# An attention kernel whose maximum units run 22 units ahead of the exponents in place of 24

## The chip, the cores and the metric

The kernel runs on one core of one Trainium2 chip. The metric is the device time of one execution in microseconds (us). The kernel before takes 745.16 us, the median of three runs (744.57 to 745.41).

## The reference

The input x has 4 batch rows of 1024 tokens with 128 features. One layer is computed in float32:

```python
q, k, v = proj(Wq, bq), proj(Wk, bk), proj(Wv, bv)          # 16 heads of 8 features
scores = einsum('bqhd,bkhd->bhqk', q, k) / sqrt(8) - slopes[head] * key_position
attn = softmax(scores)
out = einsum('bhqk,bkhd->bqhd', attn, v) @ Wo.T + bo
x = layernorm(x + out)
x = layernorm(x + linear(mxfp4_quantise(x), mxfp4_quantise(weight)) + bias)
```

The softmax needs the maximum of each query's 1024 scores before its exponents can be taken.

## The kernel before

**Two passes over the scores.** Work is cut into 32 halves: 4 batch rows, and in each 8 halves (4 slots of 4 heads, each with 2 halves of 512 queries). A half has 16 units, `PAIRS` in the code. The scores are computed twice. In the maximum pass a unit is 128 queries of one head against all 1024 keys: TensorE writes two PSUM banks of 128x512 (L545, in `max_half`) and VectorE reduces them to one column of negated maxima (L996, in `take_pair`). In the exponent pass the scores are turned the other way, keys on the partitions: a unit is two tiles of 128 keys by 512 queries (L582, in `exp_half`), each exponentiated by ScalarE out of one of three ring banks (L949). TensorE then multiplies the exponents with the values (L598, in `weigh_values`, mostly every second unit).

**The shift.** The exponent pass gets the maximum as two extra rows of the query operand, so that the matmul itself subtracts it. These rows take a trip. When the 16 maxima of a half are there, GpSimd splits them into two bf16 parts (L1323 and L1326). VectorE transposes them (L1004, in `shift_turn`). SyncE stores them to memory (L373), waits until the store has landed, and loads them into the rows of `q_stack` by two DMAs (L379, all in `place_shift`). TensorE waits for the two loads (`shift_loaded`) at unit 0 of each half. In the code of `batch_row` on TensorE that wait stands ahead of the maximum matmuls of the same unit, so nothing behind it in TensorE's queue can go.

**The lead.** `LEAD` is the number of units by which the maximum pass runs ahead. The first `LEAD` maximum units come before any exponent and have a form of their own: three matmuls (L726 to L728), a relu on ScalarE (L938) and a custom operation on VectorE (L1218), with four bank pairs. From then on, at exponent unit k of half h, TensorE issues the maximum matmuls of unit 16h + k + `LEAD`, its exponent matmuls interleaved with them, and VectorE takes that maximum. A maximum's matmuls wait until the unit two before it is taken (`max_taken`, two bank pairs). With a lead of 24 the last maximum of the next half is taken at k = 7, and `shift_turn` stands at k = `SHIFT_AT` + 2 = 10. The first half's shift is turned in the lead itself, after its 18th unit; that place is a number of its own.

**The rest.** While row b is in its exponents, the projections of row b+1 and the tail of row b-1 (output projection, layer norms, quantisation, linear layer) run between the units at fixed places; TensorE's own turns are at k = 6 and 12. In the last row the maxima end `LEAD` units before the exponents, and from `OUT_FROM` on the banks that they leave free widen the exponents' ring from three banks to six. All orders are written out in the code; each engine works through its own in order.

Of the kernel before, what the change touches and what calls it, by code (L numbers as in the profile page):

```python
# [19 lines left out]
HALVES = 2 * SLOTS  # L20
TOTAL_HALVES = B * HALVES
PAIRS = 16
LEAD = PAIRS + 8
PARTS = 4
SHIFT_AT = 2 * PAIRS - LEAD
TERMS = [(0, 0), (0, 1), (0, 2), (1, 0), (1, 1), (2, 0)]
# [106 lines left out]

OUT_FROM = TURN_AT[B - 1, HALVES - 2, "exp", 2 * (2 * PAIRS - LEAD)]
OUT_BANKS = 6
# [17 lines left out]
def ahead(h, k):  # L153

    n = h * PAIRS + k + LEAD
    return n // PAIRS, n % PAIRS
# [7 lines left out]
def layer(nc, x, Wq, bq, Wk, bk, Wv, bv, Wo, bo, Wf, bf_, dw, da, bias_rows, one_rows, ident_f, ident_b, spread,  # L164
# [8 lines left out]
    with ctx:  # L173
# [145 lines left out]
        def _(sp):  # L319
# [68 lines left out]
            def load_residual(r, b, tiles):  # L388
                if not (isinstance(r, int) and r == 0):
                    if isinstance(r, int):  # L390
                        sp.wait_ge(tail_g, g_tail(r - 1, "residual2"))
                    else:


                        sp.wait_ge(max_taken, (r + 1) * (HALVES * PAIRS) + LEAD)
                a, z = tiles
# [139 lines left out]
        def _(pe):  # L536
# [13 lines left out]
            def wait_bank(turn):  # L550

                if TURN_AT[turn] < 3:
                    pe.wait_ge(max_taken, LEAD)
                    return
# [163 lines left out]
            def lead_max(m):  # L718

                h, k = divmod(m, PAIRS)  # L720
                head, q0 = max_head(k), (h % 2) * HALF + k // HPS * 128
                rows, hp = slice(head % 2 * TILE, head % 2 * TILE + BIAS_END), head // 2
                queries, (first, second) = q_stack[rows, 0, hp, q0:q0 + 128], (lead_slot(m)[:, n, :] for n in range(2))
                if m >= 4:
                    pe.wait_ge(max_taken, m - 3)
                nc.tensor.matmul(first, queries, k_stack[rows, 0, hp, 0:512], start=True, stop=True)  # L726
                nc.tensor.matmul(second, queries, k_stack[rows, 0, hp, 512:1024], start=True, stop=False)  # L727
                nc.tensor.matmul(second, queries, k_minus[rows, hp, :], start=False, stop=True).then_inc(lead_ready, 1)  # L728
# [33 lines left out]
            pe.wait_ge(k_negated[1], 1)  # L762
            for m in range(2, LEAD):
                lead_max(m)
# [810 lines left out]
```

## Time and profile before

| What | Value |
| --- | --- |
| Median of the runs | 745.16 us |
| Profiled execution, own time | 742.62 us |
| Its span, first to last instruction | 740.8 us |
| VectorE busy | 658.5 us (89%) |
| TensorE busy | 675.1 us (91%) |
| ScalarE busy | 597.7 us (81%) |
| GpSimd busy | 194.6 us (26%) |
| Maximum reductions L996 on VectorE | 488 of 1216 ns, 577.6 us |
| Exponents L949 on ScalarE | 1024 of 607 ns, 534.1 us busy |
| Shift transposes, stores, loads | 32, 32 and 64 |

A busy share is the time in which an engine executed at least one instruction. Matmuls are pipelined, so TensorE at 91% need not be at its peak. What an engine waited for is read from its idle times and what ended them.

### The profile page before, as it was taken

How to read it: one execution, taken by the hardware profiler on the slowest of the kernel's cores; microseconds unless marked ns; L12 is line 12 of the kernel's file. 1: busy time of each engine (PE TensorE's matmuls, PEld its weight loads, DVE VectorE, ACT ScalarE, POOL GpSimd, SP SyncE). 2: the span in 40 equal slices, each digit the busy share in tenths (PEclk: the TensorE clock that was granted, in tenths of full speed). 3: DMA queues.
4: the chain of work that ended last, by engine and by line, in shares of the span. 5: the costliest groups of instructions: out<-in, count | busy, mean ns of one | idle time of the engine just before them, and what ended most of it. 6: DMA issues, size and time to landing. Idle time of an engine off the chain costs nothing.

```text
span 740.8 us, 12441 instructions
## 1 busy us (share of the span) xinstructions
PE 675.1 (91%) x4501; PEld 166.2 (22%) x4501; DVE 658.5 (89%) x824; ACT 597.7 (81%) x1144; POOL 194.6 (26%) x350
## 2 busy tenths in 40 slices
PE   8989999999999999999899999999899998899831
PEld 4322212221122221222222221222211121122120
DVE  5288999999999999999999999999999999996387
ACT  4478888888888888888888888898888888889900
POOL 2400120311002415450142414450142113330513
PEclk9558999999999999999999999999999999999965
DMA  2740003332041103342061103342051100000401
GB/s 69 184 113 2 16 16 100 100 93 67 16 115 51 30 16 101 101 101 58 16 143 51 31 17 100 101 100 59 17 115 52 44 2 17 16 16 16 121 21 29
DMA packets 39512, 45.13 MB, mean 61 GB/s; under 512 B 7950, under 2 KB 22421, under 8 KB 39452
## 3 DMA queue, kind: packets, MB, share of 16 engines
q1 hardware_dynamic: 38444, 44.02, 22.3%
q8 instruction: 35, 0.57, 0.3%
q10 hardware_dynamic: 1008, 0.33, 0.2%
q14 instruction: 25, 0.20, 0.1%
HBM read 21.60 MB, written 22.74 MB: 60 GB/s over the span
## 4 chain that ended last, share of the span: by engine, by line
PE 47%; DVE 45%; issue 4%; DMA 2%; ACT 1%; POOL 1%; POOLq 0%; SPq 0%; DVEq 0%; ACTq 0%
DVE neg_max L996 37%; PE psum L545 18%; PE psum L598 16%; PE psum L582 4%; DVE stats L1042 1%; PE psum L615 1%; PE psum L634 1%; ACT probs L949 1%; DVE denom L1015 1%; PE psum L726 1%; PE psum L694 1%; PE psum L727 1%; PE psum L654 1%; DMA denom<-head_outputs 1%; DVE amax L1065 1%
## 5 line engine op out<-in xcount | busy, mean ns | idle before, releaser
L996 DVE TENSOR_REDUCE neg_max<-psum 128x1 f32<-128x1024 f32 x488 | 577.6, 1216 | 32.7 <-PE psum L545 27.9
L949 ACT ACTIVATE probs<-psum 128x512 f32<-128x512 f32 x1024 | 534.1, 607 | 78.4 <-PE psum L582 78.1
L582 PE MATMUL psum<-q_stack,k_stack 53*128 53x512 bf16 x1024 | 331.6, 386 | 2.2
L545 PE MATMUL psum<-k_stack,q_stack 51*128 51x512 bf16 x976 | 290.2, 384 | 30.7 <-DVE neg_max L996 16.7
L598 PE MATMUL psum<-probs,v_stage 128*32 128x512 f32 x2048 | 273.4, 606 | 1.0 <-ACT probs L949 0.8
L545 PEld LDWEIGHTS psum<-k_stack,q_stack 51*128 51x128 bf16 x976 | 56.1, 94 | 340.8 <-DVE neg_max L996 268.2
L1323 POOL TENSOR_TENSOR shift_parts<-neg_max,zeros 128x16 bf16<-128x16 f32 x32 | 7.1, 222 | 389.0 <-DVE neg_max L996 372.4
L582 PEld LDWEIGHTS psum<-q_stack,k_stack 53*128 53x128 bf16 x1024 | 71.6, 93 | 85.1 <-ACT probs L949 80.1
L598 PEld LDWEIGHTS psum<-probs,v_stage 128*32 128x32 f32 x2048 | 40.4, 108 | 70.9 <-issue 56.6
L1350 POOL TENSOR_TENSOR v_stage<-v_full,bias_all 128x32 f32<-128x32 f32 x128 | 27.3, 254 | 5.8 <-DVE k_parts L1206 5.8
L867 ACT ACTIVATE rest<-psum 128x1024 bf16<-128x1024 bf16 (+2 forms) x6 | 4.5, 742 | 25.2 <-PE psum L645 25.2
L889 ACT ACTIVATE heads_sb<-psum 128x512 f32<-128x512 f32 x32 | 19.1, 597 | 4.8 <-PE psum L598 4.1
L1218 DVE CUSTOM_DVE_ANT_0 probs<-psum,probs 128x512 f32<-128x512 f32 x24 | 16.0, 691 | 7.3 <-ACT probs L938 6.3
L1042 DVE BATCH_NORM_STATS2 stats<-res 128x6 f32<-128x128 f32 x64 | 14.6, 280 | 7.4 <-POOL res L1376 7.3
L645 PE MATMUL psum<-idb,rest 128*128 128x128 bf16 x32 | 3.3, 241 | 19.4 <-DVE rest L1155 19.4
L615 PE MATMUL psum<-xT,wT 128*128 128x512 f32 x32 | 17.2, 634 | 0.6 <-DVE wT L1178 0.6
L938 ACT ACTIVATE probs<-psum 128x512 f32<-128x512 f32 x24 | 14.2, 597 | 3.1 <-PE psum L728 2.7
L1015 DVE RECIPROCAL denom<-denom 128x256 f32<-128x256 f32 (+1 forms) x3 | 6.8, 2282 | 10.0 <-DMA denom<-head_outputs 10.0
L1388 POOL TENSOR_TENSOR rstd<-var_eps,minus_half 128x8 f32<-128x8 f32 (+2 forms) x12 | 14.8, 1230 | 0.9
L727 PE MATMUL psum<-k_stack,q_stack 51*128 51x512 bf16 x24 | 14.9, 631 | 0.0
L728 PE MATMUL psum<-k_minus,q_stack 51*128 51x512 bf16 x24 | 14.9, 631 | 0.0
L726 PE MATMUL psum<-k_stack,q_stack 51*128 51x512 bf16 x24 | 14.4, 604 | 0.0
(133 smaller groups left out, 351.3 us busy)
## 6 DMA issues: line engine op xcount, KB each, us to landing
head_outputs<-heads_sb SPq DMA_DIRECT2D x32, 256.0 KB, 2.0
q_stack<-query_rows SPq DMA_DIRECT2D x30, 192.0 KB, 4.6
k_stack<-key_rows_scratch SPq DMA_DIRECT2D x30, 192.0 KB, 5.4
query_rows<-q_parts SPq DMA_DIRECT2D x18, 256.0 KB
key_rows_scratch<-k_parts SPq DMA_DIRECT2D x18, 256.0 KB
x_res<-in_x SPq DMA_DIRECT2D x4, 512.0 KB, 7.2
x_in<-in_x SPq DMA_DIRECT2D x3, 512.0 KB, 4.3
numer<-head_outputs SPq DMA_DIRECT2D x3, 512.0 KB, 4.7
```

The lines of the kernel that those rows point to most:

```text
L545: mm = nc.tensor.matmul(max_slot(k)[:, kh, :], q_stack[rows, slot, head // 2, q0:q0 + 128], k_stack[rows, slot, head // 2, kh * 512:(kh + ...
L582: nc.tensor.matmul(ring(b, h, "exp", 2 * k + n), k_stack[rows, slot, head // 2, kt * 128:(kt + 1) * 128], q_stack[rows, slot, head // 2, q ...
L598: mm = nc.tensor.matmul(head_sum[32 * head:32 * head + VW, :], v_stage[:, slot, kt, head, :], probs[:, HPS * (kt // 2) + head, kt % 2, :], ...
L615: nc.tensor.matmul(dst, wT[:, w, :], xT[:, n * 512:(n + 1) * 512], start=True, stop=True)\
L726: nc.tensor.matmul(first, queries, k_stack[rows, 0, hp, 0:512], start=True, stop=True)
L727: nc.tensor.matmul(second, queries, k_stack[rows, 0, hp, 512:1024], start=True, stop=False)
L889: nc.scalar.activation(heads_sb[:, h % 2, :], head_sum, ACT.Identity).then_inc(heads_copied, 1)
L949: nc.scalar.activation(probs[:, k, n, :], ring(b, h, "exp", 2 * k + n), ACT.Exp)\
L996: nc.vector.tensor_reduce(neg_max[:, h % 2, column:column + 1], max_slot(k), op=ALU.max, axis=AX.XY, negate=True).then_inc(max_taken, 1)
L1042: last = nc.vector.bn_stats(stats[:, t, :], res[:, t, :])
L1218: nc.vector.tensor_tensor_reduce(out=probs[:, m % PAIRS, 1, :], in0=lead_slot(m)[:, 0, :], in1=lead_excess(m), scale=-1.0, scalar=FLOAT_MA ...
L1350: last = nc.gpsimd.tensor_tensor(v_stage[:, slot, t, :, 0:HD], v_full[:, t, cols].rearrange("p (h d) -> p h d", d=HD), bias_all[:, 0, cols ...
```

## The change

One constant changes. Three things follow from it, since the code works them out of it: the number of units in the lead; the unit at which VectorE turns the next half's shift, k = 10 before and k = 12 now (`SHIFT_AT` is 8 before and 10 now); and the place from which the exponents' ring has six banks, k = 8 of the last row's seventh half before and k = 10 now.

```diff
 PAIRS = 16
-LEAD = PAIRS + 8
+LEAD = PAIRS + 6
 PARTS = 4
 SHIFT_AT = 2 * PAIRS - LEAD
```

**VectorE, from the end of the lead on.** L1218 is a maximum of the lead (each has a second row that writes its column), L996 a maximum of the main part, L1004 the turn of a shift. Before:

```order
L1218 ISA neg_max 128x1
L996 TENSOR_REDUCE neg_max<-psum 128x1 x11
L1004 STREAM_TRANSPOSE shift_turned<-shift_parts 128x32
L996 TENSOR_REDUCE neg_max<-psum 128x1 x16
L1004 STREAM_TRANSPOSE shift_turned<-shift_parts 128x32
```

After:

```order
L1218 ISA neg_max 128x1
L996 TENSOR_REDUCE neg_max<-psum 128x1 x13
L1004 STREAM_TRANSPOSE shift_turned<-shift_parts 128x32
L996 TENSOR_REDUCE neg_max<-psum 128x1 x16
L1004 STREAM_TRANSPOSE shift_turned<-shift_parts 128x32
```

Eleven maxima of a half stand ahead of the turn before, thirteen now; so five stand behind it, up to the half's end, before, and three now.

**TensorE, at the end of the lead**, as a difference with the semaphores that a row waits for (L726 to L728 are one lead unit, L545 the first maximum of the main part, L582 the first exponent matmul):

```order
 L728 MATMUL psum<-k_minus,q_stack 128x512
-L726 MATMUL psum<-k_stack,q_stack 128x512 [waits max_taken]
-L727 MATMUL psum<-k_stack,q_stack 128x512
-L728 MATMUL psum<-k_minus,q_stack 128x512
-L726 MATMUL psum<-k_stack,q_stack 128x512 [waits max_taken]
-L727 MATMUL psum<-k_stack,q_stack 128x512
-L728 MATMUL psum<-k_minus,q_stack 128x512
 L545 MATMUL psum<-k_stack,q_stack 128x512 [waits max_taken,shift_loaded0]
```

Two lead units go, and the row behind them waits for the shift as before.

**TensorE, where the maxima end** in the last row (L598 are the value matmuls), as a difference:

```order
 L582 MATMUL psum<-q_stack,k_stack 128x512
 L598 MATMUL psum<-probs,v_stage 32x512 x4
-L582 MATMUL psum<-q_stack,k_stack 128x512 x4
+L545 MATMUL psum<-k_stack,q_stack 128x512
+L582 MATMUL psum<-q_stack,k_stack 128x512
+L545 MATMUL psum<-k_stack,q_stack 128x512
```

The maxima of two units more stand between the exponents. GpSimd's and SyncE's rows stand in the same order as before.

## Rows read from the trace of the kernel before

**Rows 1.** The page: busy shares, and TensorE's clock in 40 slices.

```profile
PE 675.1 (91%) x4501; PEld 166.2 (22%) x4501; DVE 658.5 (89%) x824; ACT 597.7 (81%) x1144; POOL 194.6 (26%) x350
...
PEclk9558999999999999999999999999999999999965
```

**Rows 2.** Waits: engine and line, what it waited for, us, times, longest.

```profile
DVE neg_max L996 <- PE psum L545: 27.9, 78, 1.6
```

**Rows 3.** Timeline (start, us, engine, line, tiles, count, idle before), first shift.

```profile
44.91 0.21 DVE L1004 STREAM_TRANSPOSE shift_turned<-shift_parts 128x32 bf16<-128x32 bf16 x1
...
47.12 1.30 SPq L379 DMA_DIRECT2D q_stack<-shift_scratch  x2
...
49.18 0.08 DVE L1218 DVE_READ_ACCUMULATOR2_ANT neg_max<- 128x1 f32 x1
...
49.78 0.60 PE L545 MATMUL psum<-k_stack,q_stack 51*128 51x512 bf16 x1 [1.88 <-DMA q_stack<-shift_scratch]
...
50.84 1.23 DVE L996 TENSOR_REDUCE neg_max<-psum 128x1 f32<-128x1024 f32 x1 [1.58 <-PE psum L545]
```

**Rows 4.** Timeline of a half without extra work, from its turn on.

```profile
187.18 0.20 DVE L1004 STREAM_TRANSPOSE shift_turned<-shift_parts 128x32 bf16<-128x32 bf16 x1
...
189.37 1.24 SPq L379 DMA_DIRECT2D q_stack<-shift_scratch  x2
...
191.59 1.07 PE L598 MATMUL psum<-probs,v_stage 128*32 128x512 f32 x8
192.59 0.39 PE L545 MATMUL psum<-k_stack,q_stack 51*128 51x512 bf16 x1
...
193.23 1.23 DVE L996 TENSOR_REDUCE neg_max<-psum 128x1 f32<-128x1024 f32 x1
```

**Rows 5.** VectorE: a turn and the two maxima behind it.

```profile
662.52 0.20 DVE L1004 STREAM_TRANSPOSE shift_turned<-shift_parts 128x32 bf16<-128x32 bf16 x1
662.65 2.36 DVE L996 TENSOR_REDUCE neg_max<-psum 128x1 f32<-128x1024 f32 x2
```

**Rows 6.** VectorE: turns, and the next half's first maximum, in other halves.

```profile
86.58 0.20 DVE L1004 STREAM_TRANSPOSE shift_turned<-shift_parts 128x32 bf16<-128x32 bf16 x1
...
93.36 1.23 DVE L996 TENSOR_REDUCE neg_max<-psum 128x1 f32<-128x1024 f32 x1
...
226.42 0.20 DVE L1004 STREAM_TRANSPOSE shift_turned<-shift_parts 128x32 bf16<-128x32 bf16 x1
...
233.69 1.16 DVE L996 TENSOR_REDUCE neg_max<-psum 128x1 f32<-128x1024 f32 x1
...
352.32 0.20 DVE L1004 STREAM_TRANSPOSE shift_turned<-shift_parts 128x32 bf16<-128x32 bf16 x1
...
358.86 1.23 DVE L996 TENSOR_REDUCE neg_max<-psum 128x1 f32<-128x1024 f32 x1
```

**Rows 7.** Around the last maxima: VectorE, ScalarE, TensorE.

```profile
675.96 2.54 DVE L996 TENSOR_REDUCE neg_max<-psum 128x1 f32<-128x1024 f32 x2 [0.23 <-PE psum L545]
679.13 0.21 DVE L1004 STREAM_TRANSPOSE shift_turned<-shift_parts 128x32 bf16<-128x32 bf16 x1 [0.63 <-POOL shift_parts L1326]
...
678.63 5.00 ACT L949 ACTIVATE probs<-psum 128x512 f32<-128x512 f32 x10 [0.23 <-PE psum L582]
...
685.90 0.60 PE L582 MATMUL psum<-q_stack,k_stack 53*128 53x512 bf16 x2
```

**Rows 8.** GpSimd's first operation behind a layer norm, and VectorE's behind the same.

```profile
293.00 1.04 POOL L1334 CAST k_parts<-k_full 128x1024 bf16<-128x1024 f32 x1
...
296.59 0.68 DVE L1065 TENSOR_REDUCE amax<-q_full 128x16 f32<-128x512 f32 x1
```

**Rows 9.** TensorE: value matmuls at the low clock, and an idle time.

```profile
56.57 1.94 PE L598 MATMUL psum<-probs,v_stage 128*32 128x512 f32 x8
...
300.18 0.39 PE L545 MATMUL psum<-k_stack,q_stack 51*128 51x512 bf16 x1 [1.10 <-DVE neg_max L996]
```

## The prediction

> **What bounds the kernel now.** I read the page's busy shares first. Three engines are over 80% busy and none is idle in any stretch, so shares alone decide nothing [rows 1]. The waits are next: VectorE's maxima L996, the largest group (577.6 us), waited for TensorE 78 times, 27.9 us together, over a main part of some 630 us [rows 2]. VectorE is all but full there: what it loses at one place it has no room to make up at another. So the question for every edit is what it does to VectorE's next maximum. Then I read the timeline of single halves for the one chain that leaves the engines: turn, store, load, first matmul of the half.
>
> In a half without extra work the turn starts at 187.18, the loads are issued from 189.37 to 190.61, TensorE's first maximum matmul of the next half starts at 192.59, which is 5.41 us after the turn, and VectorE takes it at 193.23, 6.05 after the turn [rows 4]. TensorE was in value matmuls until then (191.59 to 192.66, same rows), so this matmul was not held by the shift, whatever wait it carries.
>
> **When the shift lands.** Only the first shift shows it: there TensorE had nothing else to do and idled 1.88 us until the loads had landed. The turn starts at 44.91, the loads are issued from 47.12 to 48.42, the matmul starts at 49.78 [rows 3]. From the end of the issue that is 1.36 us. In the half above the issue ends 3.43 after the turn, so the landing lets TensorE go at 3.43 + 1.36 = 4.79. TensorE came at 5.41, so 0.62 us of room is left before the change.
>
> A page of the Trainium skill would have it earlier: "DMA: Bandwidth & Descriptors" (Anatomy of one DMA) puts a DMA's fixed cost at about 2.0 us; two of them behind the 0.2 us to the first issue give 4.2 in place of 4.79, and the sum below would be 18 us smaller by that estimate. The rows show 2.2 us from the turn to the loads' issue and 2.66 from there to the matmul, and the second load's own issue is in it; I go by the rows.
>
> **The main part: the turn comes two units later.** VectorE's two maxima after a turn end at 662.65 + 2.36 = 665.01 against a turn at 662.52; since a turn starts 0.08 before the end of the maximum ahead of it (186.03 + 1.23 against 187.18 would read the same), the same point two units later is 2.40 us behind the old turn [rows 5]. From there it is 6.05 - 2.40 = 3.65 us to the next half's first maximum. What that maximum needs now is 4.79 for the landing plus 0.64 from TensorE's start to VectorE's (192.59 to 193.23 [rows 4]) = 5.43 us. It comes 1.78 us late. TensorE's wait stands ahead of its maximum matmuls, so no maximum can be made meanwhile; the two bank pairs are drained by then. The same distance, turn to next half's first maximum, in the other halves [rows 6], with their counts among the 30 halves that follow a turn in the main part:
>
> - 6.05 (193.23 - 187.18): 10 halves, 1.78 late each, 17.8 us.
> - 6.54 (358.86 - 352.32): 4 halves about so, 5.43 - 4.14 = 1.29 late, 5.2 us.
> - 6.78 (93.36 - 86.58), TensorE's second own turn lies in between: 12 halves about so, 1.05 late, 12.6 us.
> - 7.27 (233.69 - 226.42), with own turn and a reciprocal: 4 halves about so, 5.43 - 4.87 = 0.56 late, 2.2 us.
>
> Sum 37.8 us, 1.26 a half. The bounds: below, each half might win back what VectorE idles in it now, 27.9 us in all, a floor of +10; above, what the landing might take more, for which the nearest row is TensorE's longest wait at the start, 1.88 against my 1.80 here, hardly more. I take off 1.5 us in all: after a late start the second unit finds both bank pairs free and need not wait for VectorE, worth at most 0.1 a half (0 to 3).
>
> **The start.** Two lead units less on TensorE, ScalarE and VectorE. The turn of the first shift keeps its place after unit 18, so the landing does too. The lead ends at 49.26 on VectorE, and the first main matmul waits until 49.78 for the shift [rows 3]. Without two units (some 1.4 us, two of the 0.7 us operations) TensorE only waits longer. Worth 0; it would be worth at most the 1.4 if that wait were gone. The two units come back as main ones, and these are in the halves' length already.
>
> **The end.** Two exponent units now carry a maximum: 1.20 us each by the pace of rows 5 (2.40 for two) against 1.00 (ten exponents in 5.00 [rows 7]): +0.4. The last half's shift: its maxima end at 675.96 + 2.54 = 678.50, the turn starts at 679.13, TensorE reaches that half at 685.90 [rows 7]. Now the turn starts 2.4 later, 681.5, lands at 686.3, and TensorE comes at 686.3: 0, at most 0.5. Six banks two units later: in those two units the exponents go at the maxima's pace anyway. 0.
>
> **GpSimd and SyncE.** Neither queue changes its order, but what stands behind the split on GpSimd goes two units later. The tightest is the normalisation of the third half: GpSimd was past it at 293.00 and VectorE needs it at 296.59 [rows 8]. 3.6 us of room, 2.4 used. Hidden; without that room it would be 1 us in each of two rows. Loads of the next stacks are needed two units later: nothing.
>
> **Sum.** 37.8 - 1.5 + 0.4 = +36.7 us on the profiled execution's 742.62: 779.3. The median shown is 2.5 above that execution, so 781.9; I say 782.
>
> **The rivals.**
>
> A. *VectorE makes it up.* The lost time closes the gaps that VectorE has at TensorE's own turns. For it: 27.9 us of such gaps [rows 2]. Against: they come where TensorE does its own work, at k = 6 to 8 and 12 to 14, and 1.8 us lost at k = 0 do not make TensorE faster there; the second bank pair is as full in either case. If half the gaps went: 782 - 14 = 768.
>
> B. *TensorE's clock falls in the new waits.* It stood at the lower of its two levels (1.2 GHz) from 19 to 60 us though TensorE was busy, and was slow to come back [rows 1]; a group of value matmuls takes 1.94 us there [rows 9] against 1.07 [rows 4]. Each half would get an idle stretch of up to 1.8 us. Against: one of 1.10 us at 300.18 did nothing to it [rows 9]. If each wait cost two groups at the low level, 2 x 0.87 x 30 = 52 us more, 834; if the clock stayed low, eight groups a half, 209 us more, 991. The Trainium skill speaks for this one ("TensorE: Matmul & The Clock Gate", HAM oscillation): waits for DMA between short bursts of matmuls can throttle TensorE at every tile.
>
> C. *The other side: shorter.* The shift is there in time in the main part, and only the ends count. Its place is the wait at unit 0, its price the 1.4 us of two lead units less 0.4 at the end: 744.2. It decides if the loads let TensorE go within 5.41 - 2.40 = 3.01 us after the turn. Against: the second load's issue alone ends at 3.43 [rows 4].
>
> D. *No effect.* Most of the halves have room that I don't see. 745 to 748. Against it speaks the same row.
>
> **How the numbers follow.** The forecast 80%, its own range 773 to 789: landing 0.1 either way is 3 us, winning back 0 to 3, pace of own turns some more. A 7%, B 8%, C 2%, D 3%, of which 1% is within 0.2%. The range stays at 773 to 789, which leaves A, B, C and D out, 20%. A measurement of this kernel tells 0.2% (1.5 us) from no change: faster 0.02, same 0.01, slower 0.97.
>
> **What would show it.** In the profile after: L1004 two maxima later; the wait of TensorE's L545 for the shift loads some 30 times, 1.5 us or so each, 1.8 in plain halves; VectorE's wait for TensorE at L996 from 27.9 us to about 65; turn to turn 21.1 us in place of 19.4 in plain halves; the first exponent at the same time; the clock as before. Wrong if the waits for the shift stay few (landing earlier), if the other gaps shrink (A), or if the clock line dips (B).

## The result: 6.8% slower, and the profile after

The changed kernel takes 793.69 us, the median of four runs (790.39 to 798.52), beside 744.87 for the kernel before. The ratio is 1.0676, with a 95% interval of 1.0649 to 1.0704: 49 us more. I had forecast 782 with a range of 773 to 789. The direction and the place were right, the size was too small by 12 us and the range missed it.

The profiled execution took 792.99 us, its span is 791.2 us against 740.8, so 50.4 us have to be found. First the page: busy shares, and the lines that answer to [rows 1].

```profile
PE 690.5 (87%) x4499; PEld 171.6 (22%) x4499; DVE 665.7 (84%) x822; ACT 596.2 (75%) x1142; POOL 193.8 (24%) x350
...
PEclk9559999999999999999999999999999999999965
```

No engine works much longer (VectorE 658.5 to 665.7 us), all shares fall. The new time is therefore mostly waiting. TensorE alone is busy 15 us more, with two matmul rows fewer: some of them took longer. The page's clock line shows nothing of it in its coarse slices.

Next the waits of the changed kernel (engine, line, what was waited for: us, times, longest), which answer to [rows 2]:

```profile
ACT probs L949 <- PE psum L582: 130.2, 224, 3.3
...
DVE neg_max L996 <- PE psum L545: 74.5, 115, 3.0
...
PE psum L545 <- DMA q_stack<-shift_scratch: 43.0, 31, 3.2
```

TensorE waited for the shift's loads 31 times, before once (1.88 us [rows 3]). Without the first that is 39.8 us in 30 waits, 1.3 each. VectorE's waits for TensorE grow from 27.9 to 74.5 us.

The timeline of the changed kernel around a plain half's end, which answers to [rows 4]:

```profile
177.48 0.20 DVE L1004 STREAM_TRANSPOSE shift_turned<-shift_parts 128x32 bf16<-128x32 bf16 x1
177.61 3.49 DVE L996 TENSOR_REDUCE neg_max<-psum 128x1 f32<-128x1024 f32 x3
182.83 1.22 DVE L996 TENSOR_REDUCE neg_max<-psum 128x1 f32<-128x1024 f32 x1 [1.74 <-PE psum L545]
...
179.68 1.25 SPq L379 DMA_DIRECT2D q_stack<-shift_scratch  x2
...
182.19 0.39 PE L545 MATMUL psum<-k_stack,q_stack 51*128 51x512 bf16 x1 [1.63 <-DMA q_stack<-shift_scratch]
```

Three maxima behind the turn, then nothing for 1.74 us. The loads' issue ends at 180.93, 3.45 after the turn, and TensorE goes 4.71 after it (my 4.79). VectorE's next maximum comes 5.35 after it (my 5.43). So far the mechanism is the one forecast, to a tenth.

Where is the rest? Stretches of the changed kernel, two from turn to turn and two short ones (start and end, length; busy time of TensorE, its weight loads, VectorE, ScalarE and GpSimd; granted clock; DMA share and rate):

```profile
177.48:198.55 21.07, 18.98 (x132) 3.88 (x128) 18.89 (x18) 17.01 (x34) 0.80 (x4) 1.00 0.18 52
198.55:220.72 22.17, 20.17 (x132) 4.14 (x128) 18.89 (x18) 17.01 (x34) 2.11 (x10) 0.92 0.04 13
...
117.79:121.20 3.41, 3.41 (x20) 0.73 (x16) 2.45 (x4) 2.38 (x6) 0.00 (x0) 0.50 0.00 0
...
203.12:206.53 3.41, 3.31 (x16) 0.72 (x16) 2.23 (x2) 2.06 (x4) 0.00 (x0) 0.50 0.00 0
```

The half of the first of these rows, in the kernel before:

```profile
167.80:187.18 19.38, 18.91 (x132) 3.79 (x128) 18.89 (x19) 17.01 (x34) 0.82 (x4) 1.00 0.21 57
```

The first row of the changed kernel is what I forecast for a plain half (21.1, before 19.38). The second has the same 132 matmuls, the same VectorE and ScalarE time, and is 1.10 us longer: its clock is 0.92 on average, for it holds the stretch from 203.12 to 206.53 at the lower level. There are ten such stretches in this execution between 61 and 732 us, 34 us together. The kernel before has none from 61 us to its last maximum, where its granted clock is 1.00. Each of the ten begins in a wait for the shift or some 2 us behind one at most. At the start of that one:

```profile
203.22 0.61 PE L545 MATMUL psum<-k_stack,q_stack 51*128 51x512 bf16 x1 [1.59 <-DMA q_stack<-shift_scratch]
...
205.06 1.77 PE L598 MATMUL psum<-probs,v_stage 128*32 128x512 f32 x8
```

A maximum's matmul takes 0.61 us in place of 0.39, the value matmuls 1.77 in place of 1.07 [rows 4]. That is rival B of the prediction, in a milder form than I had priced. It comes on top of the forecast's mechanism and does not stand in its place.

### The profile page after: what moved, and what is told of

It reads as the page before. It is cut to its first block, busy times and chain, and to the rows that moved or that the text cites. A ratio compares the mean times of both kernels' runs of the same rounds, so it can differ in the third digit from the quotient of the medians.

```text
span 791.2 us, 12431 instructions
## 1 busy us (share of the span) xinstructions
PE 690.5 (87%) x4499; PEld 171.6 (22%) x4499; DVE 665.7 (84%) x822; ACT 596.2 (75%) x1142; POOL 193.8 (24%) x350
## 4 chain that ended last, share of the span: by engine, by line
PE 44%; DVE 30%; DMA 15%; issue 6%; SPq 2%; ACT 1%; POOL 1%; POOLq 0%; DVEq 0%; ACTq 0%
DVE neg_max L996 23%; PE psum L545 17%; PE psum L598 15%; DMA shift_scratch<-shift_turned 8%; DMA q_stack<-shift_scratch 7%; PE psum L582 5%; SPq L379 2%; DVE stats L1042 1%; ACT probs L949 1%; DVE shift_turned L1004 1%; PE psum L726 1%; PE psum L694 1%; PE psum L634 1%; PE psum L727 1%; PE psum L654 1%
## 5 line engine op out<-in xcount | busy, mean ns | idle before, releaser
L996 DVE TENSOR_REDUCE neg_max<-psum 128x1 f32<-128x1024 f32 x490 | 580.8, 1218 | 79.1 <-PE psum L545 74.5
L545 PE MATMUL psum<-k_stack,q_stack 51*128 51x512 bf16 x980 | 293.0, 394 | 65.2 <-DMA q_stack<-shift_scratch 43.0
L582 PE MATMUL psum<-q_stack,k_stack 53*128 53x512 bf16 x1024 | 333.9, 395 | 3.7 <-ACT probs L949 0.2
L598 PE MATMUL psum<-probs,v_stage 128*32 128x512 f32 x2048 | 281.0, 622 | 0.8 <-ACT probs L949 0.6
L545 PEld LDWEIGHTS psum<-k_stack,q_stack 51*128 51x128 bf16 x980 | 60.8, 96 | 373.5 <-DVE neg_max L996 239.9
L582 PEld LDWEIGHTS psum<-q_stack,k_stack 53*128 53x128 bf16 x1024 | 73.2, 94 | 98.8 <-ACT probs L949 89.7
L598 PEld LDWEIGHTS psum<-probs,v_stage 128*32 128x32 f32 x2048 | 40.8, 109 | 71.4 <-issue 54.4
L1218 DVE CUSTOM_DVE_ANT_0 probs<-psum,probs 128x512 f32<-128x512 f32 x22 | 14.7, 691 | 7.2 <-ACT probs L938 6.3
L727 PE MATMUL psum<-k_stack,q_stack 51*128 51x512 bf16 x22 | 13.7, 631 | 0.0
L728 PE MATMUL psum<-k_minus,q_stack 51*128 51x512 bf16 x22 | 13.7, 631 | 0.0
L726 PE MATMUL psum<-k_stack,q_stack 51*128 51x512 bf16 x22 | 13.2, 606 | 0.0
```

The source lines that it names most:

```text
L545: mm = nc.tensor.matmul(max_slot(k)[:, kh, :], q_stack[rows, slot, head // 2, q0:q0 + 128], k_stack[rows, slot, head // 2, kh * 512:(kh + ...
L582: nc.tensor.matmul(ring(b, h, "exp", 2 * k + n), k_stack[rows, slot, head // 2, kt * 128:(kt + 1) * 128], q_stack[rows, slot, head // 2, q ...
L598: mm = nc.tensor.matmul(head_sum[32 * head:32 * head + VW, :], v_stage[:, slot, kt, head, :], probs[:, HPS * (kt // 2) + head, kt % 2, :], ...
L996: nc.vector.tensor_reduce(neg_max[:, h % 2, column:column + 1], max_slot(k), op=ALU.max, axis=AX.XY, negate=True).then_inc(max_taken, 1)
```

## The experiments

All times are medians beside runs of the kernel before on the same chip, ratios with their 95% interval. They ran in three groups: first the turn alone, the lead alone, five fillers and the maxima ahead of the wait; then the collision removed, the change once more, half the dose and the earlier first shift; last two fillers and both side costs out. The kernel before took 745.0, 743.4 and 742.3 us in these groups, so ratios compare better than microseconds do.

**The turn alone.** Is it the late turn, or the shorter lead?

```diff
-                            if k == SHIFT_AT + 2:
+                            if k == SHIFT_AT + 4:
```

This is on the kernel before, lead 24.

> Lead of 24 as before, the shift's turn alone two units later (k = 12). Theory 1 (the turn's place is all: 30 waits of TensorE for the shift cost about 38 us, and clock falls in some of these waits about 12 more): 790 to 798 us, as with the whole change, with 5 to 15 short stretches at the low clock. Theory 2 (the shorter lead itself costs, since fewer maxima stand between the passes): near 745, and the rest is the lead's. A mixture would lie between.

Measured: 790.65 us, 1.0612 (1.0590 to 1.0634). The clock's mean is 0.98 in the main part, with six stretches at the low level, two of them twice as long as the others. TensorE's 30 waits for the shift add up to 39.0 us, 39.8 with the whole change. With the longer lead kept, nearly all of the cost is there.

**The lead alone**, the turn back at k = 10, on the changed kernel (where `SHIFT_AT` is 10):

```diff
-                            if k == SHIFT_AT + 2:
+                            if k == SHIFT_AT:
```

> Lead of 22 as in the change, the turn at k = 10 as before, one maximum behind the last one of its half. Theory 1: 744 to 747 us (the end's +0.4, GpSimd's split is 0.6 us and has 1.2 us), no wait for the shift in the main part, the clock at its upper level throughout. Theory 2: near 790.

Measured: 750.44 us, 1.0068 (1.0042 to 1.0093). Of the 49 us, 44 are gone; 5 stay, where I had expected 0 to 2. In the profile 28 of the 30 halves are as long as before to within 0.5 us. Two are longer, the fifth halves of the second and third batch row: 25.00 and 23.41 us against 21.55. Timeline of that kernel there, first GpSimd, then VectorE:

```profile
299.74 2.14 POOL L1340 TENSOR_TENSOR k_parts<-rest,k_parts 128x1024 bf16<-128x1024 f32 x1
...
300.10 1.81 DVE L1073 TENSOR_SCALAR amax<-amax 128x32 f32<-128x32 f32 x1
301.83 1.21 DVE L996 TENSOR_REDUCE neg_max<-psum 128x1 f32<-128x1024 f32 x1
```

And of the kernel before:

```profile
297.44 2.13 POOL L1340 TENSOR_TENSOR k_parts<-rest,k_parts 128x1024 bf16<-128x1024 f32 x1
...
300.04 0.17 DVE L1073 TENSOR_SCALAR amax<-amax 128x32 f32<-128x32 f32 x1
300.12 1.22 DVE L996 TENSOR_REDUCE neg_max<-psum 128x1 f32<-128x1024 f32 x1
```

An operation of 32 columns takes 1.81 us in place of 0.17 and ends within 0.03 us of GpSimd's operation, which started 0.36 before it. That operation is the last step in which GpSimd splits the keys of the next batch row into bf16 parts. The semaphores do not join the two. GpSimd runs 2.3 us later than before, as it does behind a split that waits for a maximum two units later, and so this last step falls onto VectorE's small one. A page of the Trainium skill, "SBUF — State Buffer" (SBUF: two separate sides), states a rule that fits: GpSimd's instructions and those of VectorE that run in a two-port mode, which a `tensor_scalar` like this one can enter, share one pair of ports; the one that starts first holds it for its whole instruction, and the other blocks. The trace agrees, with 1.64 us of blocking. Around it TensorE waits for VectorE (1.10, 1.25 and 0.61 us, where before it waited 1.10 [rows 9] and 0.29), and in the first of the two halves the clock fell once:

```profile
305.38:308.80 3.42, 3.42 (x19) 1.75 (x12) 2.80 (x5) 1.53 (x3) 1.77 (x1) 0.50 0.97 316
```

**The collision removed.** VectorE's five small steps are moved behind GpSimd's operation, on the kernel with lead 22 and turn at 10.

```diff
-                            if h == 4 and 1 <= k <= 5:
-                                (amax_kept, block_power, block_scale, block_inverse, block_factor)[k - 1](tb, all_tiles)
+                            if h == 4 and 3 <= k <= 5:
+                                for step in ((amax_kept, block_power), (block_scale, block_inverse),
+                                             (block_factor,))[k - 3]:
+                                    step(tb, all_tiles)
```

> Lead of 22 and turn at k = 10 as in the run of that kind, and in the fifth half VectorE's five small steps behind the block maxima come at k = 3 to 5 in place of k = 1 to 5. In that run one of them (128x32) took 1.81 us beside a GpSimd operation that ended at the same moment, and two halves grew by 3.5 and 1.9 us. If the collision is what cost the 5.5 us: 745 to 747, the step back at 0.2 us. If the shorter lead itself costs something in these halves: 750 as before.

Measured: 744.90 us, 1.0021 (1.0005 to 1.0038). The step is back at 0.17 us (timeline of VectorE in that kernel), and both halves are at 21.94:

```profile
304.81 0.17 DVE L1073 TENSOR_SCALAR amax<-amax 128x32 f32<-128x32 f32 x1
305.02 0.18 DVE L1079 TENSOR_SCALAR power<-amax 128x32 int32<-128x32 int32 x1
```

So the collision, with the clock stretch that followed it once, cost 3.5 us by the ratios and 4.5 by the two halves of the profiled executions, out of the 5. What is left of a lead of 22 against 24 is 0.2%.

**Matmuls in the wait.** Does the clock fall because TensorE is empty, and what does it cost? On the changed kernel, at unit 0 of each half, ahead of the wait for the shift:

```diff
                         if k == 0:
+                            if more:
+                                pe.wait_ge(max_taken, (mb * HALVES + mh) * PAIRS + mk - 1)
+                                for _ in range(FILL):
+                                    nc.tensor.matmul(max_slot(mk)[:, 0, :], idb[:, :], k_minus[:, 0, :],
+                                                     start=True, stop=True)
                             pe.wait_ge(shift_loaded[h % 2], 32 * (b * SLOTS + h // 2 + 1))
```

> The change, and in each wait for the shift TensorE first runs five matmuls of 512 columns (1.07 us at the upper clock) into the bank that the next maximum will overwrite. The outputs do not change. Theory 1: the maxima come as late as with the change, so the 38 us stay, but the clock holds its upper level and the other 11 to 13 us go: 780 to 784, no or nearly no short low stretches. Theory 3 (the 13 us above my sum are other queueing behind the late units, not the clock): 792 or more, since the matmuls only add work. If the filler delays TensorE in the halves with short waits: some us more.

Measured with FILL = 5: 784.98 us, 1.0543 (1.0525 to 1.0561). From 61 us to the last maximum TensorE is never at the low level, and the maxima come as late as without it:

```profile
201.96 1.25 PE L784 MATMUL psum<-k_minus,idb 128*128 128x512 bf16 x5
203.82 0.39 PE L546 MATMUL psum<-k_stack,q_stack 51*128 51x512 bf16 x1 [0.61 <-DMA q_stack<-shift_scratch]
...
204.46 2.36 DVE L1002 TENSOR_REDUCE neg_max<-psum 128x1 f32<-128x1024 f32 x2 [1.90 <-PE psum L546]
```

Adding work made the kernel faster by 9 us. The same with FILL = 2:

> The change with two matmuls of filler (0.43 us) in each wait in place of five. If the clock's falls follow from how empty TensorE is in the wait, there are fewer than the change's ten or eleven: 0 to 8, and 785 to 794. If any filler at all holds the clock: as with five, 785. If the filler has nothing to do with it: ten or so, 794.

Measured: 785.79 us, 1.0573 (1.0541 to 1.0604), again no low stretch. Stretches of the main part with their granted clock (the third number from the end), in the kernel with two fillers and in the changed one:

```profile
62.00:724.00 662.00, 610.39 (x4157) 141.38 (x4158) 597.25 (x630) 540.10 (x1036) 161.18 (x269) 1.00 0.20 53
```

```profile
61.00:732.00 671.00, 606.35 (x4092) 140.22 (x4084) 596.55 (x629) 538.30 (x1034) 160.63 (x269) 0.97 0.19 52
```

From VectorE's first maximum of the main part to the end of its last it is 670.7 us there and 681.2 with the change. The 10.5 us between them are the clock's share of this execution, 1.05 for each of the ten stretches. By the medians of the two runs of the change and the two with fillers it is 8 to 12. The single lengths from turn to turn say the same: leaving out the first and the last, the 19 without a low stretch agree with the kernel with two fillers to 0.16 us each, and the ten with one are 0.3 to 1.3 us longer, 10.0 together. VectorE's waits for TensorE are 64.0 us with two fillers, where I had forecast about 65.

**The change itself once more**, in the second group:

> The change itself once more, to stand beside the others on one chip: 790 to 797 us, about ten short stretches at the low clock, their number not the same as in the first profile.

Measured: 796.47 us, 1.0703 (1.0672 to 1.0734), with eleven low stretches, some in the same halves as in the first execution and some in others. The waits are the same to 0.1 us (43.1 us, 31 times). The scatter of the changed kernel, 790 to 798 us, is much wider than that of the kernels with fillers, 784 to 787; this fits a number of falls that differs from execution to execution. The stretches themselves are on record for the profiled ones alone, but each execution has its mean granted clock, and one short stretch takes 0.002 off it. The fastest execution of the change (790.39 us) has a mean of 0.940, the two slowest (797.84 and 798.52) have 0.928 and 0.930.

**Half the dose.** The kernel before, the turn at `SHIFT_AT + 3`, one unit later.

> Lead of 24, the turn one unit later (k = 11), half the dose. The landing then lets TensorE go at 1.20 + 4.79 = 5.99 us after the old turn against its own arrival at 5.41 in plain halves and 5.9 to 6.15 in the others. Theory 1 (the wait is the difference of these two, and it comes in only where that is positive): 10 halves x 0.58 + 4 x 0.1 = 6.2 us, 750 to 752, and the clock does not fall, since the waits are short. Rival (cost in proportion to the turn's distance, from queues that go along with it): half of the change's 49 us, 768 to 770.

Measured: 750.17 us, 1.0086 (1.0059 to 1.0113): 6.4 us (4.4 to 8.4) where the sum said 6.2 and proportion 24. The clock stays at 1.00. TensorE waited for the shift 13 times, 7.2 us with the start's 1.9:

```profile
PE psum L545 <- DMA q_stack<-shift_scratch: 7.2, 13, 1.9
```

So the cost begins where the landing comes after TensorE's own arrival, and is not a price for each unit.

**Maxima ahead of the wait.** On the changed kernel, at unit 0 both maximum matmuls are issued and only the exponent matmul waits:

```diff
-                        if k == 0:
-                            pe.wait_ge(shift_loaded[h % 2], 32 * (b * SLOTS + h // 2 + 1))
                         for n in range(2):
-                            if more:
+                            if more and (k > 0 or n == 0):
                                 max_half(mb, mh, mk, n)
+                            if k == 0 and n == 0:
+                                if more:
+                                    max_half(mb, mh, mk, 1)
+                                pe.wait_ge(shift_loaded[h % 2], 32 * (b * SLOTS + h // 2 + 1))
                             wait_bank((b, h, "exp", 2 * k + n))
```

> The change, but at unit 0 of a half both maximum matmuls stand ahead of the wait for the shift, which only the exponent matmul needs. Theory 1 (VectorE starves because the maximum matmuls stand behind the wait): unit 0's maximum comes in time and unit 1's is late by some 1.0 us in plain halves and 0 to 0.5 in the others, 16 us in all: 759 to 764, a few us more if the clock still falls. Theory 4 (what costs is the exponent side's delay, not VectorE's): 785 to 795 as with the change.

Measured: 786.10 us, 1.0560 (1.0536 to 1.0585). Theory 1, with 759 to 764, fell; theory 4, the exponent side's delay, had 785 to 795. VectorE gets unit 0's maximum in time, and the time goes again in the two units behind it (timeline of that kernel, VectorE, then TensorE):

```profile
201.15 2.48 DVE L998 TENSOR_REDUCE neg_max<-psum 128x1 f32<-128x1024 f32 x2
204.51 1.23 DVE L998 TENSOR_REDUCE neg_max<-psum 128x1 f32<-128x1024 f32 x1 [0.87 <-PE psum L545]
206.46 1.23 DVE L998 TENSOR_REDUCE neg_max<-psum 128x1 f32<-128x1024 f32 x1 [0.73 <-PE psum L545]
...
203.44 0.60 PE L582 MATMUL psum<-q_stack,k_stack 53*128 53x512 bf16 x3 [1.06 <-DMA q_stack<-shift_scratch]
...
204.83 1.06 PE L598 MATMUL psum<-probs,v_stage 128*32 128x512 f32 x8
205.82 0.39 PE L545 MATMUL psum<-k_stack,q_stack 51*128 51x512 bf16 x1
```

After the landing TensorE still has the exponent matmuls of unit 0, all of unit 1 and a group of value matmuls before unit 2's maximum can start at 205.82, 2.38 us behind the landing. It takes 2.40 us for two units in a plain half too [rows 5]. TensorE's own chain is as tight as VectorE's in this half. The 0.87 and 0.73 are nearly the 1.74 of the changed kernel: moving the maximum out of the wait only spreads it. The profiled execution is 7.0 us shorter than the changed kernel's all the same. Its clock fell six times in place of ten, each time in the 2 us behind a wait of 0.7 to 1.2 us, which is worth some 4 us; and four of its lengths from turn to turn are 0.4 to 0.7 us shorter than with two fillers, 2.4 together. The other lengths between the first and the last that hold no low stretch agree with those to 0.2 us.

**The first shift a little earlier**, on the kernel with the small steps moved.

```diff
-                if m == PAIRS + 1:
+                if m == PAIRS:
                     shift_turn(0, 0)
```

> The run with the small steps later, and the first half's shift turned after the lead's 17th unit in place of its 18th. GpSimd's split is done by 44.17 us and that unit ends at 44.2, so the turn goes 0.66 us earlier and with it the first landing, for which TensorE waits: 0.5 to 0.7 us less than the run with the steps alone, 744.5 to 746. If the lead's length rather than the landing sets the first main unit: no difference.

Measured: 745.42 us, 1.0013 (0.9996 to 1.0029), no different from the 744.90 beside it. Counted from the lead's first maximum, the turn did come 0.7 us earlier and the first maximum of the main part 0.6, but the half behind it, up to the next half's first maximum, grew from 21.07 to 22.14 us. In that execution the clock rose to its upper level later after the first maximum (10 us against 7), so more of the half ran at the lower one. Whether an earlier start always gives its gain back so, or it was this execution's chance, these runs do not tell.

**Both side costs out.** The changed kernel with FILL = 5 and the small steps moved.

> The change with both side costs taken out: five matmuls of filler in each wait for the shift (as in that run) and VectorE's small steps at k = 3 to 5. What is left should be the waits alone, 38 us on the kernel before, plus at most 1 us that the filler adds in halves with short waits: 781 to 784, no low stretch, the small step at 0.2 us. If it stays at 785, the collision costs nothing here because the late landing hides it; if it goes under 780, my count of the waits is too high.

Measured: 784.46 us, 1.0559 (1.0526 to 1.0592), just above the expectation and no different from the filler alone (784.98 us, 1.0543). With the late landing in place the collision is small: in the changed kernel the step took 1.15 us, not 1.81. The two halves did shrink by 0.9 and 0.6 us here, which the medians do not show.

## Why the prediction was right in direction and missed the size

- **When the shift lands** (4.79 us after the turn): right, 4.71 in the plain half shown. The estimate of 4.2 us came from the fixed cost that the Trainium skill gives in "DMA: Bandwidth & Descriptors" (Anatomy of one DMA), a section on DMAs that GpSimd issues, while these are SyncE's. It would have been 0.5 too early; the measurement decides.
- **The main part** (30 waits, 37.8 us, "1.26 a half"): right. With two fillers, so without the clock, the main part is 43.1 us longer than before (670.7 for 627.7), and 2.4 of this are the two maxima that moved into it, which leaves 40.7. The two halves with the collision are 4.5 longer than before; in the kernel with the turn alone late, where the small step takes 0.17 us, they are 1.8 longer. Taking off the 2.8 between them leaves 37.9. The count of the halves was off by little: three of the twelve put at 6.78 read 7.09, and the halves' own distances add up to 36.8 in place of 37.8. Half the dose gave 6.4 for 6.2.
- **Winning back 1.5 us**: did not happen; the plain half's 1.69 in place of 1.78 is the earlier landing.
- **The start** (0): right. VectorE's first main maximum comes at 50.81 for 50.84 [rows 3], TensorE's wait grows from 1.88 to 3.25 us.
- **The end** (+0.4): the span behind the last maximum shrank by 3.1 us while two units of 2.4 moved ahead of it, so -0.7. A miss of 1 us.
- **GpSimd hidden**: this step failed, on a small scale. I compared GpSimd's new times with the instructions that wait for it, and there it has room as I said. I did not look at what VectorE does beside it. The place was near (the split of the keys behind that normalisation, in two rows), but the way was another. In the kernel with the turn at k = 10 it cost 3.5 to 4.5 us. In the changed one, whose small step took 1.15 us, it is 2.8 us by the comparison above and 1.5 by the two halves of the run with both side costs out.
- **The clock as before** (rival B, worth nothing in the sum): this is the step that missed the size. I had it as a case against the forecast, at 8%, at two sizes (52 us for falls at every wait, 209 for a clock that stays low), and left it out of the range. It is no alternative: it comes on top, at ten or eleven of 30 waits, 10.5 us in the profiled execution. The price of one fall was too high as well, 1.74 us where 1.05 was measured. One idle stretch of 1.10 us that did nothing had weighed too much with me; the waits here are up to 1.8 us and come 30 times. The Trainium skill's warning ("TensorE: Matmul & The Clock Gate", HAM oscillation), that waits for DMA between bursts of matmuls can throttle TensorE at every tile, had the direction. The trace agrees in part: here a third of the waits did it.
- **Rivals A, C and D** fell. VectorE's other gaps did not close (28 of the 30 halves with the turn at k = 10 kept their length), and no half had room that the rows had not shown.

The profiled execution's 50.4 us are then: 37.9 for 30 waits, 10.5 for the clock, 2.8 for the collision, -0.7 at the end; 50.5. How the 40.7 of waits and collision divide is less sure than their sum. Against the forecast for it, 779.3, the 792.99 measured are 13.7 more: 10.5 for the clock, 2.8 for the collision, 1.5 not won back and 0.1 in the waits, less 1.1 at the end; 13.8.

## What to carry to other kernels

A constant that sets how far one pass runs ahead may also place the last link of a chain through memory. Before it is changed, set the landing, counted from the turn, against the consumer's own arrival; the cost begins where the two cross and is the difference, once for each round. When such a wait opens on TensorE, add a share for the clock on top of the sum instead of treating it as a rival; here a few matmuls into a bank that would be overwritten anyway held it up. And when an engine's work slides in time, look at what runs beside it as well as at what waits for it.

## What was not expected of the hardware

- Waits of TensorE of 0.9 to 1.8 us, one in each 21 to 24 us, brought its clock to 1.2 GHz for short stretches (34 us together, ten times), each worth some 1.05 us. In the kernel with the maxima ahead it fell behind six waits of 0.7 to 1.2 us, while 1.10 us by itself did nothing in the kernel before [rows 9]. With two more matmuls in each wait, 0.60 us of work, it fell in none of the 30.
- A VectorE operation on 128x32 took 1.81 us in place of 0.17 beside a GpSimd operation of 2.14 us that had started 0.36 us before it.
- In some profiled executions the lead's first maximum comes at 34.8 us in place of 31.9, for the same program up to there. Whether it is part of the scatter of 742 to 746 us of the kernel before, no run here shows; its cause is open.
